# GpSimd's subtractions for the last MLP's weights, moved behind the split of the second attention's q

## What was changed

Before its first subtraction GpSimd no longer waits for the seventh of eight up products of the expert layer (`up_ps`), but for the second of two signals that VectorE gives when it has written the last bf16 part of a half of q (`q_lo`). The wait for ScalarE's high parts stays.

```diff
             for i, (raw, part_of) in enumerate(PIECES):
                 pool.wait_ge(w_hi, i + 1)
                 if i == 0:
-                    pool.wait_ge(up_ps, CHUNKS - 2)
+                    pool.wait_ge(A[1]["q_lo"], len(TWO_HALVES))
                 pool.tensor_tensor(part_of[LO], raw, part_of[HI], ALU.subtract).then_inc(w_lo, 1)
             rstd(3)
```

## The computation

```python
# per core: x (256, 256), ctx (256, 256), 16 heads of width 16
x = x + tanh(g_xattn[0]) * L0_xattn(layernorm(x), ctx, ctx, mask)   # projections, masked softmax
x = x + tanh(g_ffn[0]) * L0_ffn(layernorm(x))                       # 8 experts, each takes its best 64 tokens
x = x + tanh(g_xattn[1]) * L1_xattn(layernorm(x), ctx, ctx)         # causal softmax, no projections
x = x + tanh(g_ffn[1]) * L1_ffn(layernorm(x))                       # shared MLP + 8 experts, top 2 of 8
```

## Baseline

| What | us |
|---|---|
| Time, median of 3 runs | 194.91 (194.84 to 196.61) |
| Span of the profiled execution, slowest core | 194.4 |
| Busy: TensorE / VectorE / ScalarE / GpSimd | 165.3 / 101.1 / 63.8 / 37.7 |
| GpSimd's seven subtractions | 123.49 to 138.98 |
| VectorE, norm and split of q | 123.56 to 140.40 |
| TensorE busy, 121.5 to 140.4 | 6.38 of 18.90, granted clock 0.67 |
| TensorE busy, 140.4 to 146.0 | 5.55 of 5.60, granted clock 0.59 |
| TensorE busy, 152.0 to 158.0 | 6.00 of 6.00, granted clock 1.00 |

### Its profile

The page is one execution under the profiler, slowest core; times in us unless marked ns, Lnnn a source line. Parts: engine busy times, 40 slices in busy tenths (PEclk is TensorE's granted clock), DMA queues, the critical chain, the costliest instruction groups (busy, mean ns, idle before and its releaser), DMA issues.

```text
span 194.4 us, 2878 instructions; the slowest of 8 cores (191.3 to 194.4 us)
## 1 busy us (share of the span) xinstructions
PE 165.3 (85%) x1127; PEld 99.1 (51%) x1127; DVE 101.1 (52%) x247; ACT 63.8 (33%) x102; POOL 37.7 (19%) x57
## 2 busy tenths in 40 slices
PE   6787799997698999999999997533399998899993
PEld 2566646652474344444534454100377864399883
DVE  0459898736498021011210212799949746455654
ACT  2045726671470042220222049411053561243000
POOL 2189940001000400000000000799500000100000
PEclk9979789999979999999999999965559999998888
DMA  5699999999300089999999993000000000000000
GB/s 129 161 241 308 351 330 356 330 325 334 142 3 0 2 236 283 295 330 364 300 351 319 339 340 145 0 0 0 0 0 2 3 0 3 0 0 3 0 27 27
DMA packets 5341, 31.01 MB, mean 159 GB/s; under 512 B 1360, under 2 KB 2000, under 8 KB 3152
## 3 DMA queue, kind: packets, MB, share of 16 engines
q1 hardware_dynamic: 5328, 30.83, 49.1%
HBM read 30.56 MB, written 0.26 MB: 159 GB/s over the span
## 4 chain that ended last, share of the span: by engine, by line
PE 61%; DVE 25%; DMA 4%; POOL 3%; ACT 2%; issue 2%; SPq 1%; POOLq 0%; DVEq 0%; ACTq 0%
PE ps L999 14%; PE ps L1078 10%; PE ps L1023 7%; DMA maski<-in_mask 4%; PE ps L858 3%; PE ps L840 3%; PE ps L783 3%; PE ps L842 3%; DVE q L547 2%; PE ps L1010 2%; PE ps L770 2%; PE ps L1030 2%; DVE q_nat L254 2%; PE ps L976 2%; DVE mx L567 2%
## 5 line engine op out<-in xcount | busy, mean ns | idle before, releaser
L770 PE MATMUL ps<-zerosb 128*128 128x512 bf16 x87 | 27.6, 429 | 11.5 <-DVE q L547 4.0
L999 PE MATMUL ps<-gu_s,k_t 128*64 128x512 f32 x128 | 30.5, 600 | 0.0
L457 ACT ACTIVATE probs<-ps 128x512 f32<-128x512 f32 (+1 forms) x32 | 17.3, 544 | 18.6 <-PE ps L844 10.1
L695 DVE TENSOR_TENSOR probs<-probs,ps 128x512 f32<-128x512 f32 x8 | 5.5, 688 | 34.2 <-PE ps L999 32.7
L338 POOL TENSOR_SCALAR rs<-mv 128x2 f32<-128x2 f32 x4 | 0.8, 193 | 110.0 <-DVE mv L542 110.0
L770 PEld LDWEIGHTS ps<-zerosb 128*128 128x128 bf16 x87 | 8.0, 106 | 24.0 <-DVE q L547 4.5
L840 PE MATMUL ps<-q_t,k_t 99*128 99x256 bf16 (+1 forms) x64 | 15.8, 260 | 0.1
L492 ACT ACTIVATE probs<-ps 128x512 f32<-128x512 f32 x8 | 4.8, 598 | 32.0 <-PE ps L999 32.0
L1023 PE MATMUL ps<-wd_s,probs 128*64 128x256 f32 x128 | 15.2, 381 | 0.0
L842 PE MATMUL ps<-mT,head_row 128*128 128x256 bf16 x64 | 15.0, 260 | 0.0
L999 PEld LDWEIGHTS ps<-gu_s,k_t 128*64 128x64 f32 x128 | 8.3, 136 | 12.4 <-issue 11.7
(11 more groups left out here) (207 smaller groups left out, 309.3 us busy)
## 6 DMA issues: line engine op xcount, KB each, us to landing
gu_s<-in_gate_up SPq DMA_DIRECT2D x8, 2048.0 KB, 17.7
wd_s<-in_down SPq DMA_DIRECT2D x8, 1024.0 KB, 18.4
w_s<-in_w SPq DMA_DIRECT2D x1, 2048.0 KB, 13.3
wsi_s<-in_ws_in SPq DMA_DIRECT2D x1, 512.0 KB, 9.4
w_s<-in_w1s SPq DMA_DIRECT2D x1, 512.0 KB, 10.1
ctxT_s<-in_ctxT SPq DMA_DIRECT2D x1, 256.0 KB, 3.1
wk_s<-in_wk SPq DMA_DIRECT2D x1, 256.0 KB, 3.4
xs<-in_x SPq DMA_DIRECT2D x1, 256.0 KB, 4.7
```

The costliest lines, as they stand in the source:

```text
L457: act.activation(probs[g % 2][:, h, 0:width], bank(SCORE_K[h % 2])[:, 0:width], ACT.Exp).then_inc(a["p_ok"], 1)
L770: pe.matmul(bank(b).rearrange("p (a b) -> p a b", a=4), zerosb[:], bcast(zerosb[:], 1, 4), start=True, stop=True, skip_group_check=True)
L999: last = pe.matmul(bank(banks[j % 2])[64 * e:64 * e + 64, :], xin[:, d, 2 * pair + e, :], gu_s[j % GU_SLOTS][:, w, e, d, :], start=(d == 0 ...
```

## Measured

Change in run time: -3.6%.

The changed kernel takes 188.27 us (median; 187.42 to 189.20) against 194.88 us for the kernel before: a ratio of 0.964, 95% interval 0.959 to 0.970. The profiled execution has a span of 186.6 us. Ratios leave out executions in which one half of the chip ran slower, and so does the median of 185.90 us further down (without an execution of 190.77 us).

The account below looks back on a forecast made before the run. Where the change acts VectorE was taken to bound the kernel, held up by GpSimd's SBUF access while TensorE waits for q's bf16 parts. 194.9 - 12.5 - 1 + 5.5 = 186.9 us; predicted 187.0 us, range 182.5 to 190.5.

Parts of the forecast that it names:

- The gain of 12.5 us in the split: Norm and q split: without GpSimd beside it, VectorE ends the split near 127.9 instead of 140.40, 12.5 us earlier.
- The 0.40 us: Split of q: lower end of the 0.40 to 0.43 us forecast for each of its eight VectorE operations.
- the 0.42 us of a subtraction: Split of q: time that the prediction took for one VectorE subtraction without GpSimd beside it.
- Maxima read from PSUM go on beside GpSimd: Second attention: VectorE's maxima read PSUM and should not suffer beside GpSimd's subtractions, as at 0.68 us earlier.
- The two small SBUF operations per group of heads: Second attention: each may wait for GpSimd, 1.2 and 2.4 us; two or three groups, 3.5 to 7 us.
- TensorE's clock stays up, worth about 1 us: After the split: granted clock, 0.59 from 140.4 to 146.0, probably stays up with shorter gaps; about 1 us gained.
- GpSimd's results are late without harm: Second attention: GpSimd's subtractions, now 127.9 to 143.5, are needed only after it, so their lateness costs nothing.

Follow-up runs that it names:

- the median of 185.90 us further down: The changed kernel with each of GpSimd's seven subtractions cut into two halves; 185.90 us against 195.87 us, ratio 0.949.

## Afterwards

### Why the prediction was right, and where it was off

The forecast was 187.0 us with a range of 182.5 to 190.5; 188.27 us was measured. The main cause was named: GpSimd's subtractions held up VectorE's split of q, one VectorE operation for one GpSimd operation. Moving them behind the split shortened norm and split from 16.84 to 3.53 us, and 7.1 us of this came back under the second attention, where the same kind of wait moved to.

That the number came within 1.3 us is in part luck. The split gave 0.8 us more than forecast; the waits under the attention cost 1.2 us more, and 1 us that TensorE's clock should have given did not come. These errors partly cancel.

- **The gain of 12.5 us in the split.** Right in kind and nearly in size: 13.3 us. The estimate took casts at 0.40 us; with GpSimd idle they took 0.29 to 0.30. The 0.40 us, and the 0.42 us of a subtraction that was read as one without GpSimd beside it, came from the first layer, where GpSimd was running memsets; for the subtraction this made no difference (0.42 to 0.43 us with GpSimd idle). That GpSimd's operation is the unit of the wait was shown by halving its operations in the kernel before: VectorE's operations went from about 2.4 to about 1.3 us, and the kernel from 195.87 to 192.38 us. Casts, with one operand in SBUF, waited as long as subtractions with two. The Trainium skill, "SBUF — State Buffer", section "Who interferes with whom", says that a VectorE instruction with two SBUF inputs contends with a GpSimd instruction that reads SBUF, and that the later one blocks until the first has ended. The trace agrees: 0.42 us alone, 2.44 us beside GpSimd for the same subtraction.
- **Maxima read from PSUM go on beside GpSimd.** Right: 0.28 and 0.41 us, as without it.
- **The two small SBUF operations per group of heads, which write the negative maximum, each wait: 3.5 to 7 us in all, 5.5 in the sum.** Right in mechanism, too small in the sum. The prediction's own 1.2 and 2.4 us come to 3.6 us for a group, so to 7.2 for two groups and 10.8 for three; its 3.5 to 7 us are those of one to two groups, not of the two or three that it names. Two groups were hit, with 0.93, 2.26, 1.96 and 2.26 us instead of 0.17 each: 7.41 - 0.68 = 6.7 us (5.3 to 6.7 on the eight cores). With the maxima in PSUM, so that these operations read at most one operand from SBUF, all took 0.17 us beside the same subtractions and the kernel took 180.16 us against 195.62 us; without GpSimd beside it the same edit changed nothing (195.75 us). The same section of the Trainium skill's "SBUF — State Buffer" says that a VectorE instruction with at most one SBUF input, outside the modes that use both ports, doesn't contend with GpSimd; the 0.17 us agree.
- **TensorE's clock stays up, worth about 1 us.** This step failed. On the slowest core the shorter gap before the attention did keep the clock at 1.00 until 134 us, and near it (0.98) until 140. But the waits of the small operations left TensorE busy for only 2.69 of 5.60 and 3.10 of 6.00 us, and from 140 to 146 the clock was at 0.50; on each of the other cores too it fell to that level for some us between 132 and 147. The forecast counted those waits in time, and not what they do to the clock. With the maxima in PSUM, and so without the waits, the clock stayed at 1.00 through the attention on all cores, and the attention took 9.1 us less on the slowest, 2.4 us more than the 6.7 us of the waits themselves (1.5 to 2.4 us more on the eight cores). That rest is put down to the clock, which wasn't tried alone. The attention then took 22.73 us, 2.0 us less than in the kernel before (24.71), or than with the same maxima in PSUM and GpSimd's old start (24.69), so the 1 us promised was there to be had, and was lost to the waits.
- **GpSimd's results are late without harm.** Right: it ended at 142.44, and the last MLP's first products with its weights started at 165.17.

### What to carry to other kernels

Here a stream of long GpSimd operations on SBUF charged VectorE per operation, not per byte: a subtraction of 8 values per partition took 2.26 us instead of 0.17, about as long as one GpSimd operation on 1024. So put such a stream under a stage where VectorE reads from PSUM, and look there for the few small SBUF-to-SBUF operations that the critical engine waits for; keep one operand in PSUM (ratio to the kernel before 0.921 here instead of 0.964), or cut GpSimd's operations shorter (0.949). After such a move, look at TensorE's granted clock behind the new gaps too.

### What the runs showed of the hardware

Taking turns costs GpSimd little but not nothing. Seven whole subtractions took 15.5 us beside the split of q (123.49 to 138.98) and 15.1 us beside the attention (127.37 to 142.44), where fewer operations of VectorE contend. Fourteen halves took 17.1 us beside the split (124.49 to 141.60) and 16.1 us beside the attention (128.35 to 144.44), so of the 2.0 us between 15.1 and 17.1 about half goes with the halving and half with the turns.

Not every GpSimd operation held up every VectorE operation. Rows of the first layer in the kernel before, VectorE's cast and subtraction beside GpSimd's memsets:

```profile
15.15 1.59 DVE L254 CAST q_nat<-q 128x256 bf16<-128x256 f32 x1
19.00 0.43 DVE L262 TENSOR_TENSOR q_nat<-rq,q_nat 128x256 bf16<-128x256 f32 x1
15.65 0.95 POOL L365 MEMSET mT<- 128x1024 bf16 x1
18.82 0.63 POOL L374 MEMSET v_aug<- 128x480 f32 x1
```

The cast, 0.30 us with GpSimd idle, ended at 16.74, behind the memset that ended at 16.60; the subtraction kept its 0.43 us beside a memset that ran from 18.82 to 19.45. It is one instance of each, and no run tried it apart.

When the clock fell behind the waits differed between cores. On core 0 of the changed kernel it was still 0.98 in the stretch from 134 to 140, with TensorE busy for half of it, and at 0.50 in the next, when TensorE was busy again for 4.70 of 6.00 us; there the bill for an idle stretch appeared behind it, in matmuls that waited for nothing. On core 2 of the same execution it was 0.58 from 134 to 140 and 1.00 from 140 to 146.
